# A three-part decoder layer on one core: order of the loads in the Gram loop, where q's taps and norms are computed, and when the tile table is built

## The chip, the cores and the metric

One Trainium2 chip, one of its cores. The time is that of the whole program on the device, in microseconds. Engines: PE (TensorE), DVE (VectorE), ACT (ScalarE), POOL (GpSimd), and SP (SyncE), whose queue issues nearly all DMAs in program order. Waits are written out by hand with semaphores.

## What is computed

Input x is 8 batches (b) of 100 tokens of 512 features; everything is f32.

```
def attn(x):                        # gated delta rule, 16 heads of 32
    q = l2norm(silu(conv4(silu(x @ Wq.T + bq))))      # conv4: depthwise, 4 taps
    k = l2norm(silu(conv4(silu(x @ Wk.T + bk))))
    v =        silu(conv4(silu(x @ Wv.T + bv)))
    a, beta = sigmoid(x @ Wa.T + ba), sigmoid(x @ Wb.T + bb)
    for t in range(100):            # S is 32x32 for each head
        S = a[t] * (S - beta[t] * outer(S @ k[t], k[t])) + beta[t] * outer(v[t], k[t])
        o[t] = q[t] @ S
    return o @ Wo.T + bo
x = x + attn(layernorm(x))
x = x + softmax(layernorm(x) @ ctx.T / sqrt(512) + mask * -1e9) @ ctx      # 722 rows of ctx
n = rmsnorm(x) * norm_w
x = x + clip(alpha) * sum over the top 2 of 8 experts of w_e * ((silu(n @ G_e.T) * (n @ U_e.T)) @ D_e.T)   # 1408 hidden
```

## The kernel before

**Gram loop (about 74 to 148 us).** The recurrence is solved as a triangular system for each batch and head. For each b, DVE scans a broadcast row of gates into decays (EB, L1079; its input is loaded from DRAM by `decay_rows`, EB<-Ad, three buffers), and multiplies the products of keys from PE (L612) by them into BB (twelve instructions, L1113). In between PE makes the projections of v and q. SP, for each b in order: wait for the scan, store the decays (Ed<-EB, L309), wait for BB, store it in three parts (Bd<-BB, L312), load the diagonal blocks of b-1 in another layout (DG<-Bd, L304), wait until the store of the decays has landed, and load the gates of b+3 into the buffer that this frees (L295). So scan b+3 waits for a load that waits for the store of b. Behind the last b come the last diagonal blocks, the load of Wo and 26 stores of zeros (XGd<-ZR).

**Inverse and convolutions (148 to 209 us).** When all DG blocks have landed, DVE inverts the 32-row blocks in 31 steps of two instructions (L1130, L1131); POOL does the same for the 36-row block in 35 steps (L464, L466), and its step r waits for DVE's step r-1. Ahead of that, POOL makes the 16 diagonal tap matrices of q (L444; one 128x128 for each tap and chunk of 128 features; those of v were made earlier). PE convolves v in 8 groups and q in 6 (a group: 4 products of 128x400), ACT evacuates them; chunk 3 of q is left for later. Then PE transposes v, and after ACT has squared three chunks of q (L917), PE transposes the inverse in nine steps (L651), which ACT evacuates into MT (L923).

**Loop over t = 0..9.** Step t solves batch t (U in three blocks that follow one another: PE, ACT L931, PE, DVE L1139), attends to the context for batch t-1 and routes batch t-2. Step 0 also convolves chunk 3 of q, in two groups, between the blocks of U, and makes the norms of q, 32 products with one column (`query_norms`), ahead of the transposes of U.

**Experts (from about 527 us).** Each expert's weights come in 12 pieces through four slots (ST); ACT rounds a piece (L944), DVE forms the rest (L1158), which frees its slot for SP's next load (L400). At the change-over DVE splits pieces 0 and 1 in step t=8, pieces 2 to 4 behind the last rows of the routing, then builds the table of tiles (L1251 to L1266), then splits pieces 5 to 7, the rows of the first tile (L1153) and pieces 8 to 11. POOL scatters the routed rows (L481) and loads the first tile (L504) when all 16 scatters have landed. PE's first tile needs its rows' split.

An f32 product stands as two records in the trace.

Of the kernel before, what the change touches and what calls it, by code (L numbers as in the profile page):

```python
# [43 lines left out]
def decoder_layer(nc, x, ctx, ctxT, mask, WqT, WkT, WvT, bqkv, WabT, bab, conv, WoT, bo, norm_w, WrT, GU, DN, alpha, out):  # L44
# [34 lines left out]
    with ExitStack() as stack:  # L79
# [197 lines left out]
        def _(sp):  # L277
# [40 lines left out]
            diagonal_blocks(B - 1, BLK[0:2])  # L318
            sp.dma_start(Wo[:], WoT.rearrange("(k p) n -> p k n", p=P)).then_inc(S("wo_in"), 16)
# [29 lines left out]
            sp.wait_ge(S("cv_pe"), 8 + 2 * (KC - 1))  # L349
            decays(1)  # L350
            sp.wait_ge(S("vt_pe"), B)
# [3 lines left out]
            sp.wait_ge(S("cv_pe"), 16)  # L355
            sp.wait_ge(S("rows_zero"), 16 * ZPARTS)
            sp.dma_start(bo_b[:], bo.partition_broadcast(T)).then_inc(S("cw_in"), 16)
            sp.dma_start(nw_b[:], norm_w.partition_broadcast(T)).then_inc(S("cw_in"), 16)
            sp.dma_start(Wr[:], WrT.rearrange("(k p) n -> p k n", p=P)).then_inc(S("cw_in"), 16)
# [25 lines left out]
            for e in range(E):  # L385
                for n in range(PIECES):
# [18 lines left out]
        def _(pool):  # L405
# [35 lines left out]
            def tap_matrices(dst, w):  # L441
                for c in range(KC):
                    for j in range(TAPS):
                        pool.tensor_scalar(dst[c][:, j, :], ident[:], w_conv[:, w, c, j:j + 1], None, ALU.mult).then_inc(S("cw_set"), 1)  # L444

            pool.wait_ge(S("small_in"), 16 * 4)
            pool.wait_ge(S("pj_pe"), 8)
            tap_matrices(tap_mats[0], 2)
# [98 lines left out]
        def _(pe):  # L547
# [70 lines left out]
            def convolve(n, buf, banks, chunks, halves=(0, 1)):  # L618
                for c in chunks:
                    pe.wait_ge(S("cw_set"), (n * KC + c + 1) * TAPS)  # L620
                    for hf in halves:
# [10 lines left out]
            convolve(0, PBv, PS[0:4], range(KC))  # L632
            convolve(1, PBq, PS[4:8], range(KC - 1))
# [8 lines left out]
            pe.wait_ge(S("cv_act"), 8 + 2 * (KC - 1))  # L642
# [53 lines left out]
            for t in range(B + 2):  # L696
# [6 lines left out]
                if t == 0:  # L703
                    convolve(1, PBq, PS[4:8], [KC - 1], [0])
# [9 lines left out]
                if t == 0:  # L714
                    convolve(1, PBq, PS[4:8], [KC - 1], [1])
# [10 lines left out]
                if t == 0:  # L726
                    query_norms()
                    pe.wait_ge(S("wo_in"), 16)
# [7 lines left out]
                if solving:  # L736
# [9 lines left out]
                    last.then_inc(S("w_pe"), 1)  # L746
                if crossing:
# [90 lines left out]
        def _(act):  # L838
# [45 lines left out]
            def convolved(n, t, banks, chunks, halves=(0, 1)):  # L884
                for c in chunks:
                    for hf in halves:
# [22 lines left out]
            convolved(0, vT, PS[0:4], range(KC))  # L909
            convolved(1, qT, PS[4:8], range(KC - 1))  # L910
# [4 lines left out]
            def squared(c):  # L915
# [31 lines left out]
            for t in range(B + 2):  # L947
# [4 lines left out]
                if t == 0:  # L952
                    convolved(1, qT, PS[4:8], [KC - 1], [0])
# [10 lines left out]
                if t == 0:  # L964
                    convolved(1, qT, PS[4:8], [KC - 1], [1])
                    squared(KC - 1)
                if crossing:
                    act.activation(e_one[:], zero_col[:], ACT.Exp)
                if solving:
                    block_of_u(a, *BLK[2])  # L970
                if t == 0:
                    act.wait_ge(S("ns_pe"), 1)
                    act.activation(q_inv[:], PS[7][0:T, 0:B], ACT.Sqrt).then_inc(S("qn_act"), 1)
                if solving:
                    evacuated("ut_pe", bank(a, 2), a, TR[a % 2], "ut_ev")
# [72 lines left out]
        def _(dve):  # L1048
# [84 lines left out]

            def bank(b, n):
                return PS[4 * (b % 2) + n]
# [57 lines left out]
            for t in range(B + 2):  # L1193
# [21 lines left out]
                if t == 0:  # L1215
                    dve.wait_ge(S("qn_act"), 1)
                    own(ts(q_inv[:], q_inv[:], L2_EPS, None, ALU.add))
                    own(dve.reciprocal(q_inv[:], q_inv[:]))
# [8 lines left out]
                if solving:  # L1227
# [5 lines left out]
                    last.then_inc(S("wm_done"), 1)  # L1233
                if routing:
                    experts_of(z)
# [110 lines left out]
```

## Time and profile before

| | |
|---|---|
| median of 3 runs | 1002.4 us (1001.46 to 1006.13) |
| the profiled execution | 1005.65 us, span 1003.9 us |
| granted TensorE clock, mean | 0.895 of 2.4 GHz |
| busy share of the span | PE 87%, DVE 51%, ACT 34%, POOL 27% |
| chain that ended last | PE 54%, DVE 14%, DMA 13%, issue 6%, POOL 6%, ACT 5% |
| DMA | 156.81 MB, mean 156 GB/s |

The span is cut into stages by what runs in them. The chain that ended last names, at each moment, what the end waited for; the timeline of one engine gives start and duration of each instruction and, in brackets, how long the engine stood idle before it and what ended that ("issue": nothing that the profile shows, a DMA's landing among it). Instructions overlap a little, so sums go by starts.

### The profile page before, as it was taken

How to read it: one execution, taken by the hardware profiler on the slowest of the kernel's cores; microseconds unless marked ns; L12 is line 12 of the kernel's file. 1: busy time of each engine (PE TensorE's matmuls, PEld its weight loads, DVE VectorE, ACT ScalarE, POOL GpSimd, SP SyncE). 2: the span in 40 equal slices, each digit the busy share in tenths (PEclk: the TensorE clock that was granted, in tenths of full speed). 3: DMA queues.
4: the chain of work that ended last, by engine and by line, in shares of the span. 5: the costliest groups of instructions: out<-in, count | busy, mean ns of one | idle time of the engine just before them, and what ended most of it. 6: DMA issues, size and time to landing. Idle time of an engine off the chain costs nothing.

```text
span 1003.9 us, 15256 instructions
## 1 busy us (share of the span) xinstructions
PE 870.1 (87%) x5712; PEld 667.4 (66%) x5712; DVE 513.8 (51%) x896; ACT 340.6 (34%) x544; POOL 268.6 (27%) x373
## 2 busy tenths in 40 slices
PE   5977779568799988998518899999999999999995
PEld 2544445346555555555218789989989899998884
DVE  4688649701335445444577772372373722247381
ACT  3351011611223233223437651351353511135351
POOL 0332609825012012210333222112213221122221
PEclk9998789765787789879858999999999999999998
DMA  6706889524334355442439882182183821128260
GB/s 195 262 35 176 203 187 387 148 89 137 101 100 148 117 189 178 124 147 87 162 120 319 293 294 82 55 278 96 48 281 106 283 95 32 32 61 282 90 208 23
DMA packets 84242, 156.81 MB, mean 156 GB/s; under 512 B 20607, under 2 KB 53375, under 8 KB 84187
## 3 DMA queue, kind: packets, MB, share of 16 engines
q1 hardware_dynamic: 76794, 140.95, 44.2%
q0 software_dynamic: 5936, 14.95, 4.7%
q8 instruction: 34, 0.56, 0.2%
q10 hardware_dynamic: 1456, 0.18, 0.2%
q14 instruction: 22, 0.17, 0.1%
HBM read 125.49 MB, written 33.45 MB: 158 GB/s over the span
## 4 chain that ended last, share of the span: by engine, by line
PE 54%; DVE 14%; DMA 13%; issue 6%; POOL 6%; ACT 5%; SPq 1%; POOLq 0%; DVEq 0%; ACTq 0%
PE PS L549 49%; DMA ST<-in_GU 6%; DVE GWL L1158 3%; POOL MI L466 2%; ACT GWH L944 2%; POOL TT L464 2%; DMA Ed<-EB 2%; DVE BB L1113 2%; DMA XG<-XGd 1%; DMA out<-YS,g_idx 1%; DVE kT L1086 1%; PE PS L810 1%; DVE EB L1079 1%; PE PS L744 1%; DVE EE L1231 1%
## 5 line engine op out<-in xcount | busy, mean ns | idle before, releaser
L549 PE MATMUL PS<-GWH,XTH 128*128 128x384 f32 (+1 forms) x576 | 190.1, 330 | 3.7 <-issue 2.2
L549 PE MATMUL PS<-GWH,XTL 128*128 128x384 f32 (+1 forms) x576 | 186.3, 323 | 0.0
L549 PE MATMUL PS<-GWL,XTH 128*128 128x384 f32 (+1 forms) x576 | 186.0, 323 | 0.0
L549 PEld LDWEIGHTS PS<-GWH,XTH 128*128 128x128 f32 x576 | 109.4, 190 | 7.5 <-issue 7.1
L1158 DVE TENSOR_TENSOR GWL<-ST,GWH 128x1536 fp32r<-128x1536 f32 (+1 forms) x64 | 101.9, 1622 | 16.6 <-ACT GWH L944 16.0
L549 PEld LDWEIGHTS PS<-GWL,XTH 128*128 128x128 f32 x576 | 109.4, 190 | 0.4
L549 PEld LDWEIGHTS PS<-GWH,XTL 128*128 128x128 f32 x576 | 109.2, 190 | 0.0
L1283 DVE TENSOR_TENSOR HH<-HH,PS 128x384 f32<-128x384 f32 x72 | 37.3, 518 | 127.2 <-ACT HH L1010 126.3
L1010 ACT ACTIVATE HH<-PS 128x384 f32<-128x384 f32 x72 | 33.3, 462 | 186.2 <-PE PS L549 181.0
L944 ACT ACTIVATE GWH<-ST 128x1536 fp32r<-128x1536 f32 (+1 forms) x64 | 86.6, 1379 | 20.6 <-DMA ST<-in_GU 20.3
L539 POOL DMA_INDIRECT out<-YS,g_idx x18 | 28.3, 1573 | 235.0 <-DVE YS L1294 235.0
L549 PE MATMUL PS<-DWH,HTH 128*128 128x512 f32 x198 | 81.4, 411 | 3.6 <-DVE HTL L1276 3.5
L549 PE MATMUL PS<-DWH,HTL 128*128 128x512 f32 x198 | 77.6, 392 | 0.0
L549 PE MATMUL PS<-DWL,HTH 128*128 128x512 f32 x198 | 77.3, 391 | 0.0
L481 POOL DMA_INDIRECT XGd<-XN,gi x16 | 23.8, 1486 | 158.6 <-DVE XN L1189 156.2
L1276 DVE TENSOR_TENSOR HTL<-PS,HTH 128x384 fp32r<-128x384 f32 x72 | 37.4, 519 | 37.7 <-ACT HTH L1026 37.6
L1158 DVE TENSOR_TENSOR DWL<-ST,DWH 128x1536 fp32r<-128x1536 f32 (+1 forms) x32 | 49.9, 1620 | 6.1 <-ACT DWH L944 6.1
L549 PE MATMUL PS<-CT,TR 128*100 128x361 f32 x128 | 51.7, 546 | 0.6 <-ACT TR L935 0.6
L549 PE MATMUL PS<-Wo,TR 128*100 128x512 f32 x64 | 47.3, 907 | 5.0 <-ACT TR L935 5.0
L944 ACT ACTIVATE DWH<-ST 128x1536 fp32r<-128x1536 f32 (+1 forms) x32 | 41.9, 1370 | 27.8 <-PE PS L549 26.1
L1026 ACT ACTIVATE HTH<-PS 128x384 fp32r<-128x384 f32 x72 | 33.1, 460 | 42.3 <-PE PS L810 42.3
L549 PEld LDWEIGHTS PS<-DWH,HTH 128*128 128x128 f32 x198 | 37.2, 188 | 13.5 <-DVE HTL L1276 6.9
(219 smaller groups left out, 1422.1 us busy)
## 6 DMA issues: line engine op xcount, KB each, us to landing
ST<-in_GU SPq DMA_DIRECT2D x48, 768.0 KB, 6.8
ST<-in_DN SPq DMA_DIRECT2D x24, 768.0 KB, 6.1
XGd<-ZR SPq DMA_DIRECT2D x38, 390.0 KB, 12.2
CT<-in_ctxT SPq DMA_DIRECT2D x8, 1444.0 KB, 7.4
CN<-in_ctx SPq DMA_DIRECT2D x8, 1280.0 KB
ST<-in_GU SPq DMA_DIRECT2D x16, 512.0 KB, 5.2
EB<-Ad SPq DMA_DIRECT2D x8, 625.0 KB
Ed<-EB SPq DMA_DIRECT2D x8, 625.0 KB
```

The costliest lines, as they stand in the source:

```text
L464: own(pool.tensor_tensor(t, MI[:, r, a0:a0 + r + 1].unsqueeze(1).broadcast_to([P, LAST - s0, r + 1]), DG[:, NB - 1, r, s0:LAST].unsqueeze( ...
L466: pool.tensor_tensor(target, target, t, ALU.subtract).then_inc(S("mi_tail"), 1)
L481: pool.indirect_dma_start(XGd[:, :], bass.IndirectOffsetOnAxis(gi[:, b, c:c + 1], 0), XN[:, b, :], None)\
L539: pool.indirect_dma_start(out_rows[:, :], bass.IndirectOffsetOnAxis(g_idx[:, 0:1], 0), YS[:, :], None, bounds_check=NTOK - 1, oob_is_err=F ...
L549: return pe.matmul(o, l, r, start=start, stop=stop)
L944: act.activation(hi, raw, ACT.Copy).then_inc(S("hi_done"), 1)
L1010: act.activation(HH[c % 2][:, 0:w], PS[2 * (c % 2)][:, 0:w], ACT.Silu).then_inc(S("silu_done"), 1)
L1026: act.activation(HTH[:, o // P:(o + w) // P, :], PS[4 + c % 2][:, 0:w].rearrange("p (j t) -> p j t", t=P), ACT.Copy).then_inc(S("ht_hi"), 1)
L1113: last = stt(diag_cols(BB[p], i)[:, g::4, :], sums[:, :, s0:s0 + w], k_inv2[:, b:b + 1], decay[:, g::4, s0:s0 + w], ALU.mult, ALU.mult)
L1158: tt(lo, raw, hi.bitcast(F32), ALU.subtract).then_inc(S("lo_done"), 1)
L1276: tt(HTL[:, o // P:(o + w) // P, :], PS[4 + c % 2][:, 0:w].rearrange("p (j t) -> p j t", t=P), HTH[:, o // P:(o + w) // P, :].bitcast(F32) ...
L1283: tt(HH[c % 2][:, 0:w], HH[c % 2][:, 0:w], PS[2 * (c % 2) + 1][:, 0:w], ALU.mult).then_inc(S("h_done"), 1)
```

## The change

- SP in the Gram loop: the gates of b+3 are loaded ahead of the stores of BB and the loads of the diagonal blocks, not behind them. The store of the decays of b+1 thus comes behind those, where it stood right behind the load. The last store of decays comes behind the last diagonal blocks.
- SP waits for all diagonal blocks ahead of Wo and the 26 stores of zeros. The small loads (bo_b, nw_b, Wr) come before the values and keys of batch 0.
- The taps of q are made on ACT (16 activations), ahead of its evacuations of v, and not on POOL.
- PE convolves all 8 groups of q at once; step 0 has none. ACT squares four chunks; DVE adds them in three additions behind its inverse; the norms are 8 products, behind the products of U and q (`w_pe`); ACT's root and DVE's reciprocal move behind likewise.
- ACT waits for the stores of the decays ahead of MT.
- DVE builds the table of tiles ahead of the splits of pieces 2 to 4. SP waits for all scatters ahead of the last two stores of X, which stand ahead of the load of piece 6.

```diff
-            for b in range(B):
-                p = b % 2
+            def decays_out(b):
                 sp.wait_ge(S("e_done"), b + 1)
                 sp.dma_start(Ed[b], EB[b % NE][:].rearrange("r (h t) -> r h t", h=H)).then_inc(S(f"ed_out{b % NE}"), 16)
+
+            for b in range(B):
+                if b + 1 < B:
+                    decays_out(b)
                 sp.wait_ge(S("bb_done"), b + 1)
-                for i, s0, w in BLK:
-                    sp.dma_start(Bd[b, s0:s0 + w, H * s0:], BB[p][s0:s0 + w, H * s0:]).then_inc(S(f"bd_out{p}"), 16)
-                if b:
-                    diagonal_blocks(b - 1, BLK)
                 if b + NE < B:
                     sp.wait_ge(S(f"ed_out{b % NE}"), 16 * (b // NE + 1))
                     decay_rows(b + NE)
+                for i, s0, w in BLK:
+                    sp.dma_start(Bd[b, s0:s0 + w, H * s0:], BB[b % 2][s0:s0 + w, H * s0:]).then_inc(S(f"bd_out{b % 2}"), 16)
+                if b:
+                    diagonal_blocks(b - 1, BLK)
             diagonal_blocks(B - 1, BLK[0:2])
+            decays_out(B - 1)
+            sp.wait_ge(S("dg_in"), 16 * NB * B)
             sp.dma_start(Wo[:], WoT.rearrange("(k p) n -> p k n", p=P)).then_inc(S("wo_in"), 16)
...
-            sp.wait_ge(S("cv_pe"), 8 + 2 * (KC - 1))
+            sp.wait_ge(S("cv_pe"), 16)
             decays(1)
+            sp.wait_ge(S("rows_zero"), 16 * ZPARTS)
+            sp.dma_start(bo_b[:], bo.partition_broadcast(T)).then_inc(S("cw_in"), 16)
...
                     if e == 0 and n == SLOTS + 2:
+                        sp.wait_ge(S("xg_scat"), 16 * 2 * B)
                         residual(B - 2)
                         residual(B - 1)
...
-            pool.wait_ge(S("bd_out0"), 16 * NB * B // 2)
-            pool.wait_ge(S("bd_out1"), 16 * NB * B // 2)
-            tap_matrices(tap_mats[1], 1)
             for r in range(LAST - 1):
...
             def query_norms():
-                pe.wait_ge(S("sq_act"), KC)
+                pe.wait_ge(S("sq_sum"), KC - 1)
                 for b in range(B):
-                    for k in range(KC):
-                        last = mm(PS[7][0:T, b:b + 1], SQq[:, k, b, :], ones[:, 0:1], k == 0, k == KC - 1)
+                    last = mm(PS[7][0:T, b:b + 1], SQq[:, 0, b, :], ones[:, 0:1], True, True)
                 last.then_inc(S("ns_pe"), 1)
...
-                if t == 0:
-                    convolve(1, PBq, PS[4:8], [KC - 1], [0])
...
-                if t == 0:
-                    convolve(1, PBq, PS[4:8], [KC - 1], [1])
...
-                if t == 0:
-                    query_norms()
-                    pe.wait_ge(S("wo_in"), 16)
...
                     last.then_inc(S("w_pe"), 1)
+                if t == 0:
+                    query_norms()
+                    pe.wait_ge(S("wo_in"), 16)
...
             act.dma_start(DG[(B - 1) * H:, i, 0:w, 0:w], diag_block(B - 1, i, s0, w)).then_inc(S("dg_in"), 16)
-            convolved(0, vT, PS[0:4], range(KC))
-            convolved(1, qT, PS[4:8], range(KC - 1))
+            act.wait_ge(S("bd_out0"), 16 * NB * B // 2)
+            for c in range(KC):
+                for j in range(TAPS):
+                    act.activation(tap_mats[1][c][:, j, :], ident[:], ACT.Copy, scale=w_conv[:, 1, c, j:j + 1]).then_inc(S("cq_set"), 1)
+            convolved(0, vT, PS[0:4])
+            convolved(1, qT, PS[4:8])
...
-            for c in range(KC - 1):
-                squared(c)
+            for n in range(NE):
+                act.wait_ge(S(f"ed_out{n}"), 16 * len(range(n, B, NE)))
...
+            dve.wait_ge(S("sq_act"), KC)
+            for c in range(1, KC):
+                tt(SQq[:, 0], SQq[:, 0], SQq[:, c], ALU.add).then_inc(S("sq_sum"), 1)
+                dve.wait_ge(S("sq_sum"), c)
...
-            for n in range(2, EARLY):
-                weights_low(0, n)
-
...
             dve.tensor_copy(tab[:], r_tab[:, 0, :]).then_inc(S("nt_set"), 1)
+            for n in range(2, EARLY):
+                weights_low(0, n)
```

## Rows read from the trace of the kernel before

**Rows 1.** Chain that ended last, end of the Gram loop: start us, us, what.

```profile
133.05 3.27 DVE BB L1113 x12
...
142.86 5.28 DMA DG<-Bd
148.28 7.92 POOL CWq L444 x12
156.19 3.36 POOL CWl L444 x4
```

**Rows 2.** Timeline of SP, Gram loop: start us, us, what it issued.

```profile
87.34 0.64 SPq L295 DMA_DIRECT2D EB<-Ad  x1
...
117.17 0.29 SPq L295 DMA_DIRECT2D EB<-Ad  x1
```

**Rows 3.** Timeline of DVE, Gram loop: start us, us, what, idle before.

```profile
95.22 3.49 DVE L1079 TENSOR_TENSOR_SCAN EB<-EB,DI 100x1600 f32<-100x1600 f32 x1 [3.84 <-issue]
...
124.62 3.49 DVE L1079 TENSOR_TENSOR_SCAN EB<-EB,DI 100x1600 f32<-100x1600 f32 x1 [2.97 <-issue]
128.02 3.23 DVE L1113 SCALAR_TENSOR_TENSOR BB<-PS,k_inv,EB 100x128 f32<-100x128 f32 x12
```

**Rows 4.** Busy by window: us, busy by engine, PEclk, DMA share, GB/s.

```profile
94.00:104.00 10.00, 6.05 (x45) 3.81 (x44) 6.64 (x13) 1.19 (x2) 2.86 (x1) 0.84 0.77 197
```

**Rows 5.** DMA issues of the span: median us from issue to landing.

```profile
Ad<-gT SPq DMA_DIRECT2D x1, 50.0 KB, 1.9
```

**Rows 6.** Timeline of all engines, inverse and MT.

```profile
177.16 0.50 ACT L888 ACTIVATE qT<-PS 128x400 f32<-128x400 f32 x1 [2.18 <-PE PS L549]
...
183.04 2.38 ACT L917 ACTIVATE SQq<-qT 128x800 f32<-128x800 f32 x3
...
185.31 2.00 ACT L923 ACTIVATE MT<-PS 100x512 f32<-100x512 f32 x2
...
195.25 0.40 DVE L1131 TENSOR_TENSOR MI<-MI,TU 128x93 f32<-128x93 f32 x1
...
195.62 0.34 POOL L464 TENSOR_TENSOR TT<-MI,DG 128x92 f32<-128x92 f32 x1
...
207.04 0.26 POOL L466 TENSOR_TENSOR MI<-MI,TT 128x35 f32<-128x35 f32 x1
...
208.96 1.91 PE L549 MATMUL PS<-Vt,MT 32*32 32x32 f32 x32 [1.16 <-ACT MT L923]
```

**Rows 7.** Timeline of all engines, step 0 of the loop.

```profile
210.81 5.70 PE L549 MATMUL PS<-PBq,CWl 128*128 128x400 f32 x8
...
217.70 2.95 PE L549 MATMUL PS<-PBq,CWl 128*128 128x400 f32 x8
217.88 0.68 DVE L1139 TENSOR_TENSOR RR<-Vt,PS 32x512 f32<-32x512 f32 x1 [22.04 <-PE PS L549]
...
226.70 10.82 PE L549 MATMUL PS<-ones,SQq 128*100 128x1 f32 x64
226.81 0.59 ACT L931 ACTIVATE UU<-PS 36x512 f32<-36x512 f32 x1 [2.98 <-PE PS L549]
...
240.68 2.26 DVE L1231 SCALAR_TENSOR_TENSOR EE<-PS,k_inv,EE 100x400 f32<-100x400 f32 x4 [2.50 <-PE PS L744]
```

**Rows 8.** Timelines of DVE, POOL, SP and ACT, change-over to the experts.

```profile
510.02 5.09 DVE L1158 TENSOR_TENSOR GWL<-ST,GWH 128x1536 fp32r<-128x1536 f32 x3
...
510.42 5.57 POOL L481 DMA_INDIRECT XGd<-XN,gi  x1 [9.09 <-DVE XN L1189]
...
512.53 1.50 SPq L400 DMA_DIRECT2D ST<-in_GU  x2
...
517.80 1.06 ACT L944 ACTIVATE GWH<-ST 128x1024 fp32r<-128x1024 f32 x1 [4.43 <-DMA ST<-in_GU]
...
523.68 0.18 DVE L1266 CAST tab<-r_tab 100x22 int32<-100x22 f32 x1
...
530.22 3.43 DVE L1158 TENSOR_TENSOR DWL<-ST,DWH 128x1536 fp32r<-128x1536 f32 x2 [0.68 <-ACT DWH L944]
```

More of the change, by code:

```diff
@@ L354, in _ @@
             keys(0)
[L355 to L359, printed above, removed]
             sp.wait_ge(S("ns_pe"), 1)
@@ L439, in _ @@
                                    ident[0:T, 0:T].unsqueeze(1).broadcast_to([T, H, T]), ALU.mult).then_inc(S("di_done"), 1)
[L441 to L444, printed above, removed]
             pool.wait_ge(S("small_in"), 16 * 4)
             pool.wait_ge(S("pj_pe"), 8)
-            tap_matrices(tap_mats[0], 2)
+            for c in range(KC):
+                for j in range(TAPS):
+                    pool.tensor_scalar(CWv[:, c, j, :], ident[:], w_conv[:, 2, c, j:j + 1], None, ALU.mult).then_inc(S("cw_set"), 1)
             pool.wait_ge(S("bb_done"), B)
             pool.wait_ge(S("dg_in"), 16 * NB * B)
-            pool.wait_ge(S("bd_out0"), 16 * NB * B // 2)
-            pool.wait_ge(S("bd_out1"), 16 * NB * B // 2)
-            tap_matrices(tap_mats[1], 1)
             for r in range(LAST - 1):
@@ L616, in _, with convolve @@
                 done = upto
[L618 to L621, printed above, removed]
+            def convolve(n, buf, banks):
+                for c in range(KC):
+                    pe.wait_ge(S("cq_set" if n else "cw_set"), (c + 1) * TAPS)
+                    for hf in (0, 1):
                         pe.wait_ge(S("pj_ev"), 16 if n else max(8, 13 + 2 * c + hf) if c < 2 else 16)
@@ L630, in convolve @@
                         last.then_inc(S("cv_pe"), 1)
-            convolve(0, PBv, PS[0:4], range(KC))
-            convolve(1, PBq, PS[4:8], range(KC - 1))
+            convolve(0, PBv, PS[0:4])
+            convolve(1, PBq, PS[4:8])
             pe.wait_ge(S("cv_act"), 8)
@@ L640, in _ @@
                 last.then_inc(S("vt_pe"), 1)
-            pe.wait_ge(S("cv_act"), 8 + 2 * (KC - 1))
+            pe.wait_ge(S("cv_act"), 16)
             for n in range(MT_STEPS):
@@ L882, in values_and_queries, with convolved @@
                                    bias=b_qkv[:, w, c:c + 1]).then_inc(S("pj_ev"), 1)
-            def convolved(n, t, banks, chunks, halves=(0, 1)):
-                for c in chunks:
-                    for hf in halves:
+            def convolved(n, t, banks):
+                for c in range(KC):
+                    for hf in (0, 1):
                         act.wait_ge(S("cv_pe"), 8 * n + 2 * c + hf + 1)
@@ L908, in _ @@
             act.dma_start(DG[(B - 1) * H:, i, 0:w, 0:w], diag_block(B - 1, i, s0, w)).then_inc(S("dg_in"), 16)
-            convolved(0, vT, PS[0:4], range(KC))
-            convolved(1, qT, PS[4:8], range(KC - 1))
+            act.wait_ge(S("bd_out0"), 16 * NB * B // 2)
+            for c in range(KC):
+                for j in range(TAPS):
+                    act.activation(tap_mats[1][c][:, j, :], ident[:], ACT.Copy, scale=w_conv[:, 1, c, j:j + 1]).then_inc(S("cq_set"), 1)
+            convolved(0, vT, PS[0:4])
+            convolved(1, qT, PS[4:8])
             for b in range(B):
@@ L913, in _ @@
                 act.activation(Vt[:, b, :], PS[2 + b % 2][0:T, :], ACT.Copy, scale=k_nrm[:, b:b + 1]).then_inc(S("vt_ev"), 1)
-            def squared(c):
+            for c in range(KC):
                 act.wait_ge(S("cv_act"), 8 + 2 * c + 2)
                 act.activation(SQq[:, c], qT[:, c], ACT.Square).then_inc(S("sq_act"), 1)
-            for c in range(KC - 1):
-                squared(c)
+            for n in range(NE):
+                act.wait_ge(S(f"ed_out{n}"), 16 * len(range(n, B, NE)))
             for n in range(MT_STEPS):
@@ L970, in _ @@
                     block_of_u(a, *BLK[2])
+                if solving:
+                    evacuated("ut_pe", bank(a, 2), a, TR[a % 2], "ut_ev")
                 if t == 0:
@@ L973, in _ @@
                     act.activation(q_inv[:], PS[7][0:T, 0:B], ACT.Sqrt).then_inc(S("qn_act"), 1)
-                if solving:
-                    evacuated("ut_pe", bank(a, 2), a, TR[a % 2], "ut_ev")
                 if crossing:
@@ L1214, in _ @@
                     rest_of_v(a, *BLK[2])
[L1215 to L1218, printed above, removed]
                 if crossing:
@@ L1233, in _ @@
                     last.then_inc(S("wm_done"), 1)
+                if t == 0:
+                    dve.wait_ge(S("qn_act"), 1)
+                    own(ts(q_inv[:], q_inv[:], L2_EPS, None, ALU.add))
+                    own(dve.reciprocal(q_inv[:], q_inv[:]))
                 if routing:
```

7 lines of the change are left out of this document (2 added, 5 removed).

## The prediction

> **What bounds the kernel now.** I read the chain that ended last first, then the timelines around the places that the change touches. Three stretches matter. (a) In the Gram loop the end waits for DMA: behind the last BB (it ends at 133.05 + 3.27 = 136.3) come its stores and the last diagonal blocks, which land at 148.1 [rows 1]. Inside the loop DVE stands idle before four scans, 3.0 to 3.8 us each [rows 3], for the gates of b+3; SP issues those loads, for b+3 = 4 to 7, at 87.34 to 117.17, three periods of 9.9 us [rows 2]. (b) From 148.3 POOL carries the chain: 16 taps (7.92 + 3.36 us) [rows 1], and only then its inverse, which ends at 207.3 where DVE's ended at 195.7 [rows 6]. (c) Step 0 begins at 208.96 [rows 6] and puts q's last convolution and 32 norm products between the links of its own chain [rows 7]. The change-over to the experts [rows 8] is touched too.
>
> **Gram loop: a loss in the passes.** One pass moves 625 KB of gates, 625 of decays, 417 of BB and 208 of diagonal blocks (sizes from the shapes): 1.92 MB, 9.7 us at the 197 GB/s of the window 94 to 104 [rows 4]. The period was 9.9, so the DMA queue never ran dry: while SP waited for the store of the decays, stores of BB and diagonal loads lay queued behind it. Afterwards nothing lies behind that store when SP waits for it. The new load of gates starts on an empty queue and pays its own latency, for which the nearest row is the 1.9 us of the 50 KB store [rows 5]. Period: 9.7 + 1.9 = 11.6, with the load itself landing in some 5.6 us (1.9 + 625 KB at 197 = 3.2 gives 5.1; DVE got the gates of rows 2 and 3 6.5 to 7.9 us after issue) and no longer 7.5. Load 4 goes out at 87.0, load 7 at 87.0 + 3 x 11.6 = 121.8, and lands at 127.4; the scan began at 124.62 [rows 3]. So the last two BB come 2.8 later. Bounds: if only half the latency shows, 0; if the diagonal loads also slow the gates, as they did before (7.5), +4.7. I take +2.5.
>
> Its tail: from the landing of load 7 to the last diagonal block the queue carries two stores of decays, four sets of BB and five of diagonals, 4.0 MB, where before it was three, three and four, the same bytes. That took 148.1 - 124.6 = 23.5 us with some idle time; 22.5 to 23.5 behind 127.1 is 149.6 to 150.6. The last store of decays, now behind everything, is read only far later. I take the diagonals as landed at 150.5, +2.4. The zeros, held until then, finish some 2 us later than before; nothing in the chain reads them before the loop over t.
>
> **Inverse and convolutions.** Two chains now race to step 0.
> POOL and DVE: POOL starts its inverse together with DVE. While DVE ran, POOL kept in step with it: its step of 92 elements (the 23rd) began at 195.62, right at DVE's end (195.25 + 0.40), 22 steps after 159.5; the other 12 took until 207.3, 0.97 each [rows 6]. Started with DVE it is one step behind at DVE's end: DVE ends at 195.65 + 2.4 = 198.0, POOL 3 to 4 us later, 201.5; then a last transposition and the last MT evacuation (1.1): 203.
> PE and ACT: the convolutions of v and q were 14 groups, and the last evacuation stands at 177.16, 2.69 after the one before (2.18 idle + 0.50) [rows 6]. They begin 2.5 later, and now there are 16: 177.2 + 2.5 + 5.4 = 185.1. From there to the squares it was 183.04 - 177.16 = 5.9, so 191.0; four squares at 0.76 (three took 185.31 - 183.04) end at 194.0; nine evacuations at 1.1 (two take 2.00 and PE's share) end at 204.0. Step 0 starts at 204.2 instead of 208.96: **-4.7**. The taps cost POOL 11.2, yet only that much comes back, since PE and ACT are next. If the Gram loop lost nothing, this chain would give -7.2.
>
> The 16 taps on ACT: no row has a 128x128 copy from SBUF. The squares of 128x800 bound it above (0.76), a 0.2 us evacuation below; I take 0.3, 4.8 in all. They start when the last BB store has landed, about 146, and end by 151; PE's fifth group needs the first evacuation at 141.8 + 4 x 2.69 = 152.6. So they are hidden; at 0.76 each PE would stall 6 us. The Trainium skill, "VectorE: DVE Perf Modes", section on the trn2 errata, gives ScalarE 350 cycles for such a copy, an estimate of 0.29 us: by it too the sum would keep this at nothing. Three additions of DVE (128x800, about 1.0 each, as its 128x768 steps) end at 201, ahead of step 0: nothing. ACT's wait for the last store of decays ends about 153, long before MT.
>
> That POOL moves only as fast as DVE beside it (0.9 us for steps that take 0.35 alone) agrees with the Trainium skill, "GPSIMD Engine Reference", section Specifications: its SBUF interface contends with DVE instructions that have two SBUF inputs. The page names no price. If that slowed DVE as well, 62 instructions by 0.1 us, POOL's chain would end at 209 and the gain of this stage be gone.
>
> **Step 0.** The first group of chunk 3 ran from 210.81 to 216.5; without it the next products start when the block is evacuated (0.6, as in the row at 226.81), at 211.5: -4.9. The second ran to 220.6, where RR was ready at 217.88 + 0.68 = 218.6: -2.0. The norms held the transposes until 237.4; U was evacuated at 227.4: -9.9 [rows 7]. Eight norm products are 10.82/4 = 2.7 us; they lie beside DVE's 2.26 on EE, so +0.5. The small products between ran faster beside the convolutions than they do alone (the 16 of a block in 1.9 at the start of step 0, in 1.3 behind the convolution): about 1.7 back for three or four such links, an estimate. The additions of bo on POOL, the root and reciprocal end well before X needs them (the loads for them go out some 40 us earlier). Sum: **-14.6**. Cover gone (norms wholly exposed): -12.2.
>
> **Change-over.** The table (8.8 us, 515.1 to 523.9) comes first, so it ends at 518.9; and POOL's scatter, which took 5.57 beside DVE's splits [rows 8], is done before them: the first tile could be loaded 5 us earlier. But the splits of pieces 2 to 4 end at 524.0 instead of 515.1, so the loads of pieces 6 and 7 go out at 521.4, not 512.53, and land at some 526 and 527.3 (5.3 us before, from 512.53 to 517.80). On ACT and DVE they stand ahead of the tile's rows and of pieces 8 to 11. ACT then rounds piece 8 until 530.9 and DVE starts on it at 530.9, where it was 530.22 [rows 8]. SP's added wait ends before the split that it waits for anyway. Sum **+0.7**; bounds -3 (loads land in 4) and +8.9 (the whole delay).
>
> **Sum.** -4.7 - 14.6 + 0.7 = -18.6. Against the profiled execution, 1005.65, that is 987.0; it ran 3.2 above the median, so the median should go from 1002.4 to **983.8**.
>
> **Rivals.**
> 1. The early gates do help: the loop loses nothing or gains, since DVE's four idle stretches (13 us) shrink. For it: those stalls are real. Against it: the bytes fill the period. -3 more, 980.5.
> 2. The late weights cost their whole 8.9 at the change-over: the ring of four slots lets each load out only when a piece is split, and experts 0 to 2 are paced by it. Against it: before, the ring waited for the first tile, which now comes earlier. 983.8 + 8.2 = 992.
> 3. ACT's taps or the shared port hold up the second stage, +5 to 6: 989.5. Against it: ACT is idle over 2 us in each 2.7.
> 4. Slower than before: the late pieces put the ring out of step, and each of the three one-tile experts, paced by the ring, repeats the 8.9: +26.7, 1010. It decides from 6.2 us for each expert. Against it: after expert 0 the loads follow DVE's splits, not the clock.
> 5. Step 0 does not shrink since another wait stands there (keys, Wo, bo): 998. Against it: all of these have landed 10 us or more ahead.
>
> **Chances.** My forecast 0.58 (979 to 988), rival 1 0.14, 2 0.12, 3 0.09, 5 0.04, 4 0.03. The range 977 to 992 holds all but 2 in 10. A measurement of this kernel tells about 0.5%, 5 us, from no change: faster by that (under 997.4) 0.93, the same 0.04, slower 0.03.
>
> **What would show it.** SP's gate loads 11 to 12 us apart, and the last diagonal block landing at 149 to 152. POOL's first inverse step next to DVE's first, its last 3 to 4 us behind DVE's last, and MT ending on ACT, not on POOL, near 204. No gap of PE before the fifth group of v. Step 0 14 to 15 us shorter, with the norm products beside EE. The first DWL split some 17.9 earlier than 530.2. I am wrong if the loads come closer than 10 us, if POOL ends the stage, or if the distance from the last split of the routing to the first DWL grows by more than 2 us.

## The result, and the profile of the changed kernel

The changed kernel takes **990.2 us** (median of 4, 988.93 to 992.75), the kernel before 1002.4: ratio 0.9875, 95% interval 0.984 to 0.991. The range of the prediction holds it; its point, 983.8, was 6.4 us too low. The profiled execution took 992.75 us with a span of 991.1. Its page, busy time by engine, then the chain that ended last by engine:

```profile
PE 859.6 (87%) x5664; PEld 660.4 (67%) x5664; DVE 516.7 (52%) x899; ACT 345.2 (35%) x560; POOL 254.8 (26%) x357
...
PE 59%; DVE 14%; DMA 13%; ACT 6%; issue 6%; SPq 1%; POOLq 0%; POOL 0%; DVEq 0%; ACTq 0%
```

POOL has left the chain (6% before), and that is about all a sum over the span can say. The stages say more.

**The Gram loop lost 7.9 us, not 2.8.** SP's issues, changed kernel (start us, us, line, what):

```profile
86.85 0.27 SPq L295 DMA_DIRECT2D EB<-Ad  x1
87.17 1.30 SPq L318 DMA_DIRECT2D Bd<-BB  x3
88.51 2.03 SPq L304 DMA_DIRECT2D DG<-Bd  x3
90.59 0.47 SPq L308 DMA_DIRECT2D Ed<-EB  x1
...
113.48 0.29 SPq L295 DMA_DIRECT2D EB<-Ad  x1
...
125.57 0.29 SPq L295 DMA_DIRECT2D EB<-Ad  x1
```

The four gate loads of this stretch (the second, not shown, at 100.82) go out 12.9 us apart on average (9.9 in [rows 2]), the last at 125.57 where the prediction had 121.8. In this stretch the chain that ended last runs through the stores of the decays (start us, us, what):

```profile
90.59 10.16 DMA Ed<-EB
...
104.57 8.85 DMA Ed<-EB
```

The store lands 8 to 10 us after SP has issued it, and only then may the gates go out. SP now issues it 3.74 us behind the load (86.85 to 90.59), since the six issues of BB and diagonals stand between. Period = 3.7 + about 9. Meanwhile the queue runs dry (windows: us, busy by engine, PEclk, DMA share, GB/s):

```profile
100.80:113.50 12.70, 5.21 (x40) 2.78 (x32) 6.10 (x12) 0.59 (x1) 2.53 (x1) 0.78 0.72 151
...
113.00:114.00 1.00, 0.00 (x0) 0.00 (x0) 1.00 (x4) 0.00 (x0) 1.00 (x2) 0.50 0.00 0
```

The queue moved 151 GB/s over a period, where the window of [rows 4] has 197, and nothing at all in the microsecond at the next load. DVE, whose idle time ahead of a scan was 3 to 3.8 us [rows 3], now stands 5.4 to 6.9 us ahead of its last three scans:

```profile
132.53 3.49 DVE L1071 TENSOR_TENSOR_SCAN EB<-EB,DI 100x1600 f32<-100x1600 f32 x1 [6.45 <-issue]
...
140.96 3.26 DVE L1105 SCALAR_TENSOR_TENSOR BB<-PS,k_inv,EB 100x128 f32<-100x128 f32 x12 [1.80 <-PE PS L611]
154.79 0.26 DVE L1122 TENSOR_TENSOR TU<-MI,DG 128x93 f32<-128x93 f32 x1 [10.57 <-DMA DG<-Bd]
```

Last scan 132.53 instead of 124.62, last BB 140.96 instead of 133.05. From the end of the last BB to the first step of the inverse it took 10.57 where the trace of before has 12.04, so the inverse starts 6.4 late (154.79 against 148.35). PE's convolutions, which follow the loop, start 9.3 late (148.62 against 139.35): 7.9 from the loop, and 1.4 because the last projection of q ahead of them took 7.8 us at a granted clock of 0.70 (window 140.8 to 148.6), where before it took 6.4 at 0.85 (132.9 to 139.35).

**Inverse to step 0** (timeline of all engines):

```profile
148.62 21.66 PE L548 MATMUL PS<-PBv,CWv 128*128 128x400 f32 x64
...
150.22 3.62 ACT L906 ACTIVATE CWq<-ident,w_conv 128x128 f32<-128x128 f32 x12 [0.81 <-DMA Bd<-BB]
...
154.71 0.20 POOL L463 TENSOR_TENSOR TT<-MI,DG 128x4 f32<-128x4 f32 x1 [28.48 <-DMA DG<-Bd]
...
191.81 0.51 ACT L882 ACTIVATE qT<-PS 128x400 f32<-128x400 f32 x1 [2.18 <-PE PS L548]
...
201.81 0.43 DVE L1123 TENSOR_TENSOR MI<-MI,TU 128x93 f32<-128x93 f32 x1
...
207.76 0.26 POOL L465 TENSOR_TENSOR MI<-MI,TT 128x35 f32<-128x35 f32 x1
...
209.79 1.08 ACT L920 ACTIVATE MT<-PS 100x512 f32<-100x512 f32 x1 [0.23 <-PE PS L650]
...
210.92 1.91 PE L548 MATMUL PS<-Vt,MT 32*32 32x32 f32 x32 [1.17 <-ACT MT L920]
```

Taps 0.30 each and PE not held up by them, POOL beside DVE from the start, and the stage ends on ACT's last MT copy, as predicted. But that is at 210.9, **2.0 later** than in [rows 6], not 4.7 earlier.

**Step 0** (PE):

```profile
227.81 2.83 PE L548 MATMUL PS<-ones,SQq 128*100 128x1 f32 x16
...
238.79 1.19 PE L548 MATMUL PS<-Vt,MT 32*32 32x32 f32 x32
```

The last row opens step 1. From 210.92 it is 27.87 us; before, 42.67 (208.96 to 251.63). **-14.8.** By the starts of PE's products it comes apart like this: first group of chunk 3 -4.8, second group -2.0, norms -9.9, the small products between, now slower, +2.0, norms beside EE +0.3, and the products of Wo -0.4.

**Change-over** (all engines):

```profile
497.51 1.00 POOL L480 DMA_INDIRECT XGd<-XN,gi  x1 [9.10 <-DVE XN L1186]
...
507.84 1.53 SPq L405 DMA_DIRECT2D ST<-in_GU  x2
...
513.24 1.06 ACT L941 ACTIVATE GWH<-ST 128x1024 fp32r<-128x1024 f32 x1 [12.78 <-DMA ST<-in_GU]
...
517.75 0.68 PE L548 MATMUL PS<-GWH,XTH 128*128 128x384 f32 x1 [10.62 <-DVE XTL L1150]
...
518.65 3.63 DVE L1155 TENSOR_TENSOR DWL<-ST,DWH 128x1536 fp32r<-128x1536 f32 x2 [1.04 <-ACT DWH L941]
```

The routing's last operation gives way to the next at 497.1 (510.0 before). From there to the first DWL it is 21.5 us; before, 20.2. The span is 12.8 shorter in all, and step 1 began 12.8 earlier: what happens behind step 0 brings nothing and costs nothing in the end. Where the 1.3 us were made good was not traced.

### The profile page after: what moved, and what is told of

It is laid out like the page before. It is cut to its first block, busy times and chain, and to the rows that moved or that the text cites. A ratio compares the mean times of both kernels' runs of the same rounds, so it can differ in the third digit from the quotient of the medians.

```text
span 991.1 us, 15168 instructions
## 1 busy us (share of the span) xinstructions
PE 859.6 (87%) x5664; PEld 660.4 (67%) x5664; DVE 516.7 (52%) x899; ACT 345.2 (35%) x560; POOL 254.8 (26%) x357
## 4 chain that ended last, share of the span: by engine, by line
PE 59%; DVE 14%; DMA 13%; ACT 6%; issue 6%; SPq 1%; POOLq 0%; POOL 0%; DVEq 0%; ACTq 0%
PE PS L548 54%; DMA ST<-in_GU 6%; DMA Ed<-EB 3%; DVE GWL L1155 3%; ACT GWH L941 2%; DMA out<-YS,g_idx 1%; DVE kT L1078 1%; PE PS L804 1%; DMA XG<-XGd 1%; DVE EB L1071 1%; PE PS L735 1%; DVE BB L1105 1%; ACT TR L932 1%; DVE EE L1224 1%; DMA ST<-in_DN 1%
## 5 line engine op out<-in xcount | busy, mean ns | idle before, releaser
L548 PE MATMUL PS<-GWH,XTH 128*128 128x384 f32 (+1 forms) x576 | 189.9, 330 | 12.8 <-DVE XTL L1150 10.6
L1155 DVE TENSOR_TENSOR GWL<-ST,GWH 128x1536 fp32r<-128x1536 f32 (+1 forms) x64 | 102.1, 1622 | 18.8 <-ACT GWH L941 18.6
L480 POOL DMA_INDIRECT XGd<-XN,gi x16 | 19.2, 1201 | 159.5 <-DVE XN L1186 157.1
```

Source lines behind the costliest of these rows:

```text
L480: pool.indirect_dma_start(XGd[:, :], bass.IndirectOffsetOnAxis(gi[:, b, c:c + 1], 0), XN[:, b, :], None)\
L548: return pe.matmul(o, l, r, start=start, stop=stop)
L1155: tt(lo, raw, hi.bitcast(F32), ALU.subtract).then_inc(S("lo_done"), 1)
```

## Experiments

Each run is compared with the kernel before on its own chip (medians 1001.5 to 1003.0); differences below 3 us between two of them are read from the trace and not from the medians.

**e1: the Gram loop's order as before, all else changed.**

```diff
                 sp.wait_ge(S("bb_done"), b + 1)
-                if b + NE < B:
-                    sp.wait_ge(S(f"ed_out{b % NE}"), 16 * (b // NE + 1))
-                    decay_rows(b + NE)
                 for i, s0, w in BLK:
                     sp.dma_start(Bd[...], BB[...])
                 if b:
                     diagonal_blocks(b - 1, BLK)
+                if b + NE < B:
+                    sp.wait_ge(S(f"ed_out{b % NE}"), 16 * (b // NE + 1))
+                    decay_rows(b + NE)
```

> The changed kernel with one edit undone: in the Gram loop the gates of b+3 are loaded behind the stores of BB and the diagonal loads again, with the store of the decays of b+1 right behind them. Theory A (the new order lets the DMA queue run dry once in each pass, and sends the store of the decays off 3.4 us late): the gate loads come 9.9 us apart again, not 12.9; the last BB ends about 8 earlier, PE's convolutions start 9 earlier, and step 0 starts at about 202, not at 210.9. Time 990.2 - 9 = 981. Rival B (the longer period has another cause, for instance the wait of this execution's DMAs on one another, whatever the order): no change, 990.

**979.6 us** (977.8 to 982.2), ratio 0.978 (0.974 to 0.983). SP and PE of e1:

```profile
87.11 0.29 SPq L295 DMA_DIRECT2D EB<-Ad  x1
...
97.83 0.29 SPq L295 DMA_DIRECT2D EB<-Ad  x1
98.16 0.34 SPq L308 DMA_DIRECT2D Ed<-EB  x1
...
116.27 0.29 SPq L295 DMA_DIRECT2D EB<-Ad  x1
...
200.31 1.19 PE L548 MATMUL PS<-Vt,MT 32*32 32x32 f32 x32 [1.19 <-ACT MT L920]
```

The store follows its load by 0.33 us, the four loads are 9.7 apart on average, and the inverse starts at 145.30 instead of 154.79. By the medians the new order costs 10.6 us, by the start of the inverse 9.5; how far single executions scatter stands behind e3.

**e2: the load of gates first, but the store of decays directly behind it**, then BB and diagonals.

```diff
+            decays_out(0)
             for b in range(B):
-                if b + 1 < B:
-                    decays_out(b)
                 sp.wait_ge(S("bb_done"), b + 1)
...
+                if b + 2 < B:
+                    decays_out(b + 1)
```

> The changed kernel, with the store of the decays of b+1 moved right behind the load of the gates, both ahead of the stores of BB and the diagonal loads. Theory A1 (what costs is that the store of the decays goes out late, so that its landing, on which the next load waits, comes late and nothing is queued behind it): stores and diagonal loads are still queued when it lands, the queue does not run dry, the period is near 10 us and the time within 2 us of the kernel with the old order, about 982. Theory A2 (what costs is that the gates wait for nothing else to be queued ahead of them, and start cold): the loads still start on an empty queue, the period stays at 12 us or more, 988 to 990.

**980.4 us** (978.4 to 980.7). SP of e2, and its chain:

```profile
104.75 0.29 SPq L295 DMA_DIRECT2D EB<-Ad  x1
105.08 0.34 SPq L308 DMA_DIRECT2D Ed<-EB  x1
...
114.64 0.29 SPq L295 DMA_DIRECT2D EB<-Ad  x1
```

```profile
105.08 9.50 DMA Ed<-EB
```

The store takes as long as ever (9.5), the period shown is 9.9, and the mean of the three is 9.6. Between 87 and 127 us no microsecond moves less than 52 GB/s. So it is not the early load that costs, but the store put behind six issues. That the load comes early gains 1.3 us (the inverse starts at 143.99), where the stalls of [rows 3] promised more.

**e3: the kernel before with the new Gram order alone**, its last store of decays last, and ACT's wait for the stores of decays.

```diff
...
-                for i, s0, w in BLK:
-                    sp.dma_start(Bd[...], BB[...])
-                if b:
-                    diagonal_blocks(b - 1, BLK)
                 if b + NE < B:
                     sp.wait_ge(S(f"ed_out{b % NE}"), 16 * (b // NE + 1))
                     decay_rows(b + NE)
+                for i, s0, w in BLK:
+                    sp.dma_start(Bd[...], BB[...])
+                if b:
+                    diagonal_blocks(b - 1, BLK)
             diagonal_blocks(B - 1, BLK[0:2])
+            decays_out(B - 1)
...
```

> The kernel before with the new order of SP in the Gram loop alone (last store of decays last, ACT's wait for the stores of decays ahead of MT). Theory A: gate loads 12 to 14 us apart, the last diagonal block lands at 154.6 and not at 148.1; here POOL carries the next stage from that moment (taps, then its inverse), so the whole 6.4 us reach the end: 1002.4 + 6.4 = 1008.8. Rival B: no change, 1002.4. Rival C (the prediction's own size): +2.5, 1005.

**1007.8 us** (10 runs), ratio 1.007 (1.004 to 1.010): that part alone makes the kernel slower. Its inverse starts at 154.28, 5.9 later than before, and step 0 at 214.89, 5.9 later. The medians differ by 5.3, between the 6.4 of theory A and the 2.5 of the prediction's own size, and their interval (3.7 to 10) excludes the latter.

All traces tell the same of the order, with this scatter. The gate loads are 12.3 to 12.9 us apart in the changed kernel and e3 to e7, 9.6 to 9.9 in the kernel before, e1 and e8 to e11, and 9.6 and 9.3 in e2 and e12. The inverse starts at 152.7 to 154.8 in the changed kernel and e4 to e7, at 144.8 to 146.3 in e1, e8, e9 and e11, and at 144.0 and 143.7 in e2 and e12. The profiled execution of the changed kernel is the longest of its kind, so about 1 us of its 7.9 belongs to that execution; the means of the first two groups are 8.1 us apart. The medians of e7 and e8, which differ by the order alone, are 7.7 apart.

**e10 and e9: what shortened the tail behind the last BB.** In e1, e10 puts the last store of decays back in its order, and e9 drops the hold of Wo and the zeros.

```diff
-                if b + 1 < B:
-                    decays_out(b)
+                decays_out(b)
...
-            decays_out(B - 1)
```

> The kernel of e1 with the last store of decays (625 KB) back in its order, ahead of the last stores of BB. Theory H (the hold of the zeros alone brought the 2.2 us): distance from the last BB to the inverse 9.9, 979.6 us. Theory D (the store was in the way of the last BB and diagonals): +3.2, which is 625 KB at 197 GB/s: 982.8 us.

```diff
-            sp.wait_ge(S("dg_in"), 16 * NB * B)
             sp.dma_start(Wo[:], ...)
```

> The kernel of e1 (the change with the Gram loop's order of before) without SP's wait for the diagonal blocks, so that Wo and the zero rows are issued right behind the diagonals. The run of e1 began its inverse 9.86 us behind the last BB, the kernel before 12.04. Theory H (holding the zeros back keeps them from the last diagonal block, which goes out from ScalarE's queue): the distance goes back to some 12, the stage ends 2.2 us later: 981.8 us. Theory N (the prediction's: the hold changes nothing, as the zeros stood behind the diagonals anyway): the distance stays at 9.9, 979.6 us.

982.5 (981.7 to 987.3) for e10 and 980.5 (978.0 to 981.7) for e9. The first step of the inverse in e1, e10 and e9, with the idle time behind the last BB:

```profile
145.30 0.26 DVE L1122 TENSOR_TENSOR TU<-MI,DG 128x93 f32<-128x93 f32 x1 [9.86 <-DMA DG<-Bd]
```

```profile
147.03 0.26 DVE L1120 TENSOR_TENSOR TU<-MI,DG 128x93 f32<-128x93 f32 x1 [12.00 <-DMA DG<-Bd]
```

```profile
145.46 0.26 DVE L1121 TENSOR_TENSOR TU<-MI,DG 128x93 f32<-128x93 f32 x1 [9.61 <-DMA DG<-Bd]
```

The 12.04 of before comes back with the store in its order. So the last store of decays, moved out of the way, gives 2.1 us, and holding the zeros gives nothing. Theory D (the store was in the way) holds, with 2.1 us where it had 3.2; H (the hold of the zeros did it) falls.

**e5: q's taps back on POOL.**

```diff
+            pool.wait_ge(S("bd_out0"), 16 * NB * B // 2)
+            pool.wait_ge(S("bd_out1"), 16 * NB * B // 2)
+            for c in range(KC):
+                for j in range(TAPS):
+                    pool.tensor_scalar(tap_mats[1][c][:, j, :], ident[:], w_conv[:, 1, c, j:j + 1], None, ALU.mult).then_inc(S("cq_set"), 1)
...
```

> The changed kernel with q's 16 taps back on GpSimd, ahead of its rows of the inverse, and all else as changed. In the changed kernel GpSimd starts its rows at 154.71, right when the last diagonals are there, and takes 53.3 us for them, in step with VectorE; before it started at 159.53, behind 11.2 us of taps, and took 47.8. Theory X (GpSimd's end is set by its last rows, which follow VectorE's, so that the start of its work hardly matters): it starts near 161.5, ends near 209.3 instead of 208.0, and step 0 starts within 0.5 us of where it does in the changed kernel: 990.5 us. Theory Y (moving the taps has bought what it moved: start and 53 us of work): it ends near 214.8, step 0 starts at 216.5, +5.6: 996 us.

**997.4 us** (995.7 to 998.4), +7.2 by the medians: theory Y (moving the taps has bought what it moved), and more. POOL and PE of e5:

```profile
153.72 7.92 POOL L457 TENSOR_SCALAR CWq<-ident,w_conv 128x128 f32<-128x128 f32 x12 [27.89 <-DMA DG<-Bd]
...
164.98 0.51 POOL L468 TENSOR_TENSOR TT<-MI,DG 128x4 f32<-128x4 f32 x1
...
214.43 0.26 POOL L470 TENSOR_TENSOR MI<-MI,TT 128x35 f32<-128x35 f32 x1
...
216.36 1.91 PE L553 MATMUL PS<-Vt,MT 32*32 32x32 f32 x32 [1.17 <-ACT MT L922]
```

From the inverse's start to step 0 it is 62.6 us, in the changed kernel 56.1: +6.4. Theory X had put POOL's start at 161.5, with 47.8 of work behind it; it started at 165.0 (11.3 us of taps, from 153.7, when the diagonals had landed) and took 49.7. The 1.9 more of work are DVE's three additions, of which more below. POOL, started 11 us behind DVE, never catches up while DVE runs: when DVE ends its inverse, POOL begins its 23rd of 35 steps here, as before, and in the changed kernel it is ending its 31st.

**e7: ACT's squares between its evacuations**, and **e8: the same with e1's order.**

```diff
+            def squared(c):
+                act.wait_ge(S("cv_act"), 8 + 2 * c + 2)
+                act.activation(SQq[:, c], qT[:, c], ACT.Square).then_inc(S("sq_act"), 1)
...
                 for c in range(KC):
+                    if n and c:
+                        squared(c - 1)
...
-            for c in range(KC):
-                act.wait_ge(S("cv_act"), 8 + 2 * c + 2)
-                act.activation(SQq[:, c], qT[:, c], ACT.Square).then_inc(S("sq_act"), 1)
+            squared(KC - 1)
```

> The changed kernel with ScalarE's four squares of q put between its evacuations of the convolutions instead of ahead of the copies of MT. In the changed kernel they take 3.14 us right ahead of the nine MT copies (10.2 us with the transposes between), whose last ends at 210.87; GpSimd's last row ends at 208.02, and before the change 1.66 us lay between GpSimd's last row and step 0. Theory R (ScalarE's chain of squares and MT copies bounds step 0 alone): -3.1: 987 us. Theory S (GpSimd's last row is close behind it and takes over): step 0 at 208.02 + 1.66 = 209.7, -1.2: 989 us.

> The changed kernel with the Gram loop's order of before and the squares of q between the evacuations of the convolutions. The order alone ran at 979.6. There step 0 starts at 200.31, ScalarE's last MT copy ends at 200.26 and GpSimd's last row at 198.54. Theory R (ScalarE alone): -3.1: 976.5 us. Theory S (GpSimd's last row + 1.66 = 200.2): -0.1, no difference: 979.5 us.

988.7 (986.7 to 990.9) for e7 and 981.0 (976.7 to 982.6; e1 979.6) for e8. POOL, ACT and PE of e7:

```profile
206.08 0.26 POOL L465 TENSOR_TENSOR MI<-MI,TT 128x35 f32<-128x35 f32 x1
...
206.88 1.08 ACT L924 ACTIVATE MT<-PS 100x512 f32<-100x512 f32 x1 [2.54 <-PE PS L650]
...
208.01 1.91 PE L548 MATMUL PS<-Vt,MT 32*32 32x32 f32 x32 [1.17 <-ACT MT L924]
```

ACT is done with eight copies and waits 2.54 us for POOL's last row. From the inverse's start to step 0 it is 54.9 us (153.10 to 208.01), in the changed kernel 56.1: the 1.2 of theory S (POOL's last row takes over), not the 3.1 of R (ACT alone bounds step 0). POOL is second by about a microsecond. In e8 the same stretch takes 54.8, in e1 55.0: S again, which had 0.1 there.

**e6: the 32 norm products at the new place**, without DVE's additions.

```diff
-                pe.wait_ge(S("sq_sum"), KC - 1)
+                pe.wait_ge(S("sq_act"), KC)
                 for b in range(B):
-                    last = mm(PS[7][0:T, b:b + 1], SQq[:, 0, b, :], ones[:, 0:1], True, True)
+                    for k in range(KC):
+                        last = mm(PS[7][0:T, b:b + 1], SQq[:, k, b, :], ones[:, 0:1], k == 0, k == KC - 1)
...
```

> The changed kernel with q's norms as 32 products over the four chunks (no additions on VectorE), at their new place between the scores and EE. Theory P (the place covers only what TensorE would wait for EE, some 2.3 us, and the count of products is the gain): the products take 10.8 us instead of 2.83, O starts 8 us later: 998 us. Theory Q (the place alone hides them, the additions were not needed): 990 us.

**997.1 us** (992.4 to 998.5). PE of e6:

```profile
225.77 10.83 PE L548 MATMUL PS<-ones,SQq 128*100 128x1 f32 x64
```

Step 0 takes 35.3 us (208.88 to 244.14) instead of 27.9, +7.4: theory P, the count of products and not the place alone.

**e11: in e1, the 8 products at their old place.**

```diff
                     block_of_u(a, *BLK[2])
+                if t == 0:
+                    query_norms()
+                    pe.wait_ge(S("wo_in"), 16)
...
```

> The kernel of e1 with the 8 norm products (and the wait for Wo) at their old place, ahead of the transposes of U. Before, 32 products there took 10.82 us from 226.70, while U was evacuated at 227.40; 8 take 2.83, so 2.1 us would stand in the way, and at the new place they cost some 0.5. Theory P (the place brings 1.6): step 0 takes 29.5 us where the kernel of e1 had 27.1 (from 200.31 to the next step's start near 227.4), and 981.2 us. Theory Q (the count alone did it): no change in step 0, 979.6 us.

981.4 (976.7 to 984.7). The products hold up EE by 1.9 us (18.2 from step 0's start to EE, 16.3 in e1), as theory P says. But step 0 as a whole takes 27.8 us (201.53 to 229.37), not the 29.5 of theory P; e1 has 27.0, e9, with the same code there, 28.1. Windows of the last stretch, with Wo's products, in e11 and in e1:

```profile
224.20:229.40 5.20, 5.16 (x9) 1.81 (x10) 0.00 (x0) 0.00 (x0) 2.20 (x3) 0.70 0.92 259
```

```profile
221.40:227.30 5.90, 5.88 (x8) 2.03 (x8) 0.00 (x0) 0.00 (x0) 0.00 (x0) 0.61 1.02 346
```

They took 5.2 at a granted clock of 0.70 in e11 and 5.9 at 0.61 in e1, which swallows part of the 1.9. What the place alone is worth stays open, between 0 and 1.6; the count is what brought the gain.

**e4: the splits of pieces 2 to 4 ahead of the table**, SP's added wait kept.

```diff
+            for n in range(2, EARLY):
+                weights_low(0, n)
             own(tt(r_cnt[:], r_off[:, B, :], r_off[:, 0, :], ALU.subtract))
...
             dve.tensor_copy(tab[:], r_tab[:, 0, :]).then_inc(S("nt_set"), 1)
-            for n in range(2, EARLY):
-                weights_low(0, n)
```

> The changed kernel with the splits of pieces 2 to 4 ahead of the table of tiles again, the wait of SP for the scatters kept. Theory D (the ring of weight slots paces the change-over; the earlier first tile is worth nothing, since its rows' split stands behind pieces 6 and 7): the distance from the last instruction of the routing to the first DWL split goes from 21.5 back to about 20.2, so 1 us less: 989, which the measurement cannot tell from 990.2. But SP then waits for the last scatter ahead of piece 6, which may give that back. Rival E (the earlier first tile, 5 us, is a gain): 995.

989.3 (988.5 to 991.2), against 990.2: no difference. POOL and PE of e4:

```profile
494.63 5.57 POOL L480 DMA_INDIRECT XGd<-XN,gi  x1 [9.09 <-DVE XN L1186]
...
515.95 0.68 PE L548 MATMUL PS<-GWH,XTH 128*128 128x384 f32 x1 [5.07 <-DVE XTL L1150]
```

The scatter is back at 5.57 us beside the splits, the table ends 13.8 us behind the routing instead of 8.3, and still PE's first product comes 21.7 us behind the routing, in the changed kernel 20.6. The first DWL comes 22.0 behind it, not the 20.2 that theory D had expected (21.5 in the changed kernel). In both, ACT stands idle for 13 to 14 us until the weights of piece 6 have landed. But the load of that piece is held by two different things. SP waits first for the split of piece 2 and then for the scatters. In the changed kernel the split ends last and the load goes out 10.7 us behind the routing; in e4 the split is over by 496, the wait for the scatters ends at 504.0, and the load goes out 10.5 behind (2.5 in the kernel before, which has no such wait). So e4 does not show what the order of table and splits is worth alone; that would need a run without the added wait.

**e12: e2 with the squares of e7.**

> The kernel of e2 (load of gates, then store of decays, then BB and diagonals) with ScalarE's squares of q between its evacuations. In the run of e2 step 0 began at 200.72, with ScalarE's last MT copy at 200.66 and GpSimd's last row at 197.22. Theory S (GpSimd's last row + 1.66 = 198.9 takes over): -1.8: 978.5 us. Theory R (ScalarE alone): -3.1: 977.2 us. Both beat the change (990.2) by over 11; between each other the time cannot tell them, the trace can.

**978.9 us** (976.6 to 980.3), ratio 0.977 (0.974 to 0.980). POOL and PE of e12:

```profile
196.71 0.26 POOL L466 TENSOR_TENSOR MI<-MI,TT 128x35 f32<-128x35 f32 x1
...
198.64 1.91 PE L549 MATMUL PS<-Vt,MT 32*32 32x32 f32 x32 [1.17 <-ACT MT L925]
```

Step 0 starts 1.67 us behind POOL's last row, as S says (POOL's last row takes over). The kernels with the store of decays right behind the load (e1, e2, e8, e12) lie between 978.9 and 981.0, not apart by their medians, and all beat both the changed kernel (by 9 to 11 us) and the one before (by 2.2 to 2.3%).

## Why the prediction was right, and where it was 6 us off

**Wrong: the size of the Gram loop's term.** The step was "The new load of gates starts on an empty queue and pays its own latency, for which the nearest row is the 1.9 us": 9.7 us of bytes and 1.9 of latency, period 11.6, last two BB +2.8, taken as +2.5. The period was 12.9. The forecast saw rightly that the queue would run empty, but it built the period from bytes, and bytes did not set it before the change either. The chain of the kernel before runs through the same store:

```profile
98.65 8.52 DMA Ed<-EB
...
107.53 9.62 DMA Ed<-EB
```

The two loads behind these come 8.9 and 10.0 us after the loads ahead of them: the store's time, and 0.3 us until it is issued. The 197 GB/s were a mean and no ceiling: between 86 and 127 us single microseconds of that trace moved 60 to 334 GB/s. What holds the period is the interval from issue to landing of the store, 8.0 to 10.4 us in the kernel before, e1, e2 and the changed kernel alike, plus how long SP is busy before it issues it: 0.3 us there and 3.7 here. These 3.4 us stood in the trace of before, as the durations of SP's own issues for BB and diagonals (1.20 us at 121.67 and 2.50 at 122.92); the prediction counted bytes and no issues. Why a store takes that long whatever lies behind it in the queue, no run shows. The late load is 3.8 us of the miss (125.57 against 121.8), its landing 1.4 (6.96 from issue to scan, 5.6 predicted): 5.2, which with the 2.8 makes up the 7.9 of the trace, beyond the bound of 4.7.

**Too pessimistic: the tail.** "The same bytes" gave 22.5 to 23.5 us from the last load's landing to the last diagonal block; it took 22.3 (132.53 to 154.79). The bytes are the same, but the last store of decays no longer stands ahead of the last ones needed (e10: 2.1 us). The zeros are nothing, as predicted (e9).

**Right in structure, wrong by what it inherited: inverse and convolutions.** ACT's chain was sized within 0.2 us: 43.2 us from the first convolution to q's last evacuation (43.3 predicted), 5.9 to the squares (5.9), squares 3.0 (3.0), MT 10.2 (10.0). It began 9.3 late instead of 2.5, and that is the whole of -4.7 against +2.0; 1.4 of it is the lower clock ahead of the convolutions, on which the forecast had no term.

POOL ended 5.8 us behind DVE where I had 3 to 4. The step that failed is "Three additions of DVE [...] end at 201, ahead of step 0: nothing". They cost POOL 1.9 us. The same instruction of POOL beside DVE's additions (changed kernel) and without them (e6):

```profile
204.98 0.98 POOL L463 TENSOR_TENSOR TT<-MI,DG 128x99 f32<-128x99 f32 x1
```

```profile
202.49 0.35 POOL L463 TENSOR_TENSOR TT<-MI,DG 128x99 f32<-128x99 f32 x1
```

The two instructions of POOL ahead of it took 1.02 and 1.09, in e6 0.40 and 0.46, and in e6 POOL ends 3.9 us behind DVE. Step 0 did not start later for it only because ACT ended 1.2 us later still, which was luck; with the squares moved (e7, e8, e12) POOL ends the stage, and the additions are then on its path. Taps on ACT: 0.30 each, as taken, and no stall; the estimate from the Trainium skill ("VectorE: DVE Perf Modes", the trn2 errata) agrees at 0.29. DVE's inverse took 47.5 us with POOL's inverse in step beside it, and 47.3 before, with POOL first at its taps and then 11 us behind: the feared 0.1 us for each instruction did not come. By the Trainium skill, "GPSIMD Engine Reference", Specifications, the two contend; the runs show it on POOL (0.98 against 0.35), and no run has DVE's inverse without POOL at work. Taking the taps from POOL is worth 7.2 us by the medians in the changed kernel, 6.4 by the trace (e5).

**Right: step 0, -14.8 against -14.6**, also term by term: -4.8 (-4.9), -2.0 (-2.0), norms -9.9 (-9.9), +0.3 beside EE (+0.5), slower small products +2.0 (+1.7); the -0.4 of Wo's products was not forecast. (The prediction's other bound, with the norms wholly exposed, should be -12.4 by its own terms, not -12.2.) The count of norm products is the largest part (e6: 7.4). **Right: the change-over**, +1.3 in distance against +0.7, and nothing left of it at the end.

**The rivals.** 3 named the measured time (989.5) by a cause that the trace excludes: neither the taps nor the shared port moved the start of step 0. 1 (the early gates help) is true of e2 and by 1.3 us, and only with the store behind them. 2, 4 and 5 did not come about: the distance at the change-over grew by 1.3 us, once, and step 0 shrank. In figures: +2.0 - 14.8 + 0 = -12.8, the span's difference, where the forecast had -18.6; the other 0.6 of the 6.4 is that the profiled execution of the changed kernel ran 2.6 above its median, not 3.2.

**Where it was luck.** One term left its own bounds by 3 us, and 990.2 lies above the 979 to 988 that the forecast gave itself. It still fell into the range because that went up to 992 for rivals 2 and 3, whose causes did not occur.

## What to carry to other kernels

- When a DMA issue is moved within one queue, list what the moved instructions push back. Here a load went ahead, and the store that frees the buffer for the next load slid behind six issues: some 3 us in every pass, 8 to 11 in all. If a load depends on an earlier store, the period is SP's time until it issues that store plus the store's time to land; bytes per second give only a lower bound.
- A part that costs can hide in a sum that gains. A third to a half of what the other parts brought went into this one (10.6 of 22.8 us by the medians of the changed kernel and e1), and the total still looked like a success. Run the parts one at a time.
- Where two engines end a stage within a microsecond or so, freeing the one gives that microsecond and no more (e7, e8).
- Work that one engine takes over can slow another that never waits for it: DVE's additions were off every path and cost POOL 1.9 us.

## What the runs showed of the hardware that I had not expected

- A store of 625 KB took 8.0 to 10.4 us from issue to landing, whether it was issued 0.3 or 3.7 us after the load (9.50 in e2; 10.16 and 8.85 in the changed kernel): about three times the 3.2 us of its bytes at 197 GB/s.
- POOL's scatter through an indirect DMA took 5.57 us beside DVE's splits into fp32r (e4) and 1.00 us beside the small operations of the table (changed kernel).
- POOL's element-wise instructions took 0.98 to 1.09 us beside DVE's additions of 128x800 (changed kernel) and 0.35 to 0.46 without them (e6).
- Small products of TensorE ran longer where the convolutions had gone from between them: the 16 products that begin the second block of U (32 records) took 1.33 us right behind a convolution before, where the window 216.4 to 217.8 has a granted clock of 0.86, and 1.88 after, behind a wait of 0.77 us, at 0.50 (window 213.5 to 215.5), the lower of its two levels.
